# Prologue of a windowed-attention block in another order: early loads of q, half copies on ScalarE, all q rotation ahead of the scores

**Profiler page.** How to read it: one execution, slowest core, us unless ns; L and a number is a source line. 1 busy time by engine, 2 the same in 40 slices (tenths; PEclk the granted TensorE clock), 3 DMA queues, 4 the chain that set the end, 5 groups by cost and what they waited for, 6 DMA issues and landing times.

```text
span 454.8 us, 16823 instructions
## 1 busy us (share of the span) xinstructions
PE 407.8 (90%) x7070; PEld 284.7 (63%) x7070; DVE 300.4 (66%) x765; ACT 276.5 (61%) x487; POOL 209.6 (46%) x265
## 2 busy tenths in 40 slices
PE   4899964549999998999999999999789978999997
PEld 2679962327777776677776777777565534465553
DVE  1241163619999999899998888999465745616233
ACT  2250053948889999899999888778412423152322
POOL 9502126056676666365667666776279030001000
PEclk9795565959999999999999999999989989989999
DMA  6049997654575767575766565455966000000400
GB/s 185 42 183 293 218 257 285 214 184 142 173 224 196 231 205 231 185 229 201 220 209 188 192 192 200 150 184 177 230 222 175 4 0 2 0 19 0 163 20 18
DMA packets 35209, 73.29 MB, mean 161 GB/s; under 512 B 8084, under 2 KB 22061, under 8 KB 34189
## 3 DMA queue, kind: packets, MB, share of 16 engines
q1 hardware_dynamic: 34270, 70.68, 49.6%
q0 software_dynamic: 144, 1.32, 0.8%
q10 hardware_dynamic: 720, 0.22, 0.2%
HBM read 42.24 MB, written 28.84 MB: 156 GB/s over the span
## 4 chain that ended last, share of the span: by engine, by line
PE 82%; issue 8%; DVE 5%; POOL 2%; ACT 1%; DMA 1%; SPq 0%; DVEq 0%; POOLq 0%; ACTq 0%
PE ps L978 21%; PE ps L1001 10%; PE ps L1023 9%; PE ps L983 6%; PE ps L1142 4%; PE ps L1189 4%; PE ps L943 4%; PE ps L1004 3%; PE ps L936 3%; PE ps L1009 2%; PE ps L1084 2%; PE ps L1156 1%; PE ps L1035 1%; PE ps L899 1%; PE ps L924 1%
## 5 line engine op out<-in xcount | busy, mean ns | idle before, releaser
L978 PE MATMUL ps<-slabs 128*32 128x401 f32 x528 | 117.8, 512 | 22.1 <-POOL slabs L597 20.7
L978 PE MATMUL ps<-prb,slabs 128*32 128x401 f32 x494 | 113.6, 515 | 0.0
L1388 DVE CUSTOM_DVE_ANT_0 scn<-ps,con 128x401 f32<-128x401 f32 x120 | 64.6, 571 | 32.5 <-PE ps L983 32.2
L776 ACT ACTIVATE exb<-scn,lowest 128x401 f32<-128x401 f32 x120 | 74.2, 621 | 10.7 <-DVE lowest L1388 10.6
L983 PEld LDWEIGHTS ps<-con,slabs 128*32 128x32 f32 x960 | 42.9, 112 | 49.1 <-issue 48.2
L590 POOL TENSOR_TENSOR slabs<-con,qrot 128x192 f32<-128x192 f32 (+4 forms) x67 | 30.6, 460 | 81.1 <-DVE slabs L1378 75.2
L1378 DVE COPY_PREDICATED slabs<-con,zt 128x1152 f32<-128x1152 int32 x41 | 67.0, 1634 | 0.1
L983 PE MATMUL ps<-con,slabs 128*32 128x128 f32 x960 | 61.1, 276 | 1.1 <-issue 1.1
L765 ACT ACTIVATE prb<-slabs 64x1169 f32<-64x1169 f32 x40 | 47.2, 1180 | 13.7 <-DVE slabs L1378 13.0
L1001 PE MATMUL ps<-con,exb 128*128 128x128 f32 x360 | 49.3, 281 | 0.5 <-DVE pm L1413 0.3
L1023 PE MATMUL ps<-pm,slabs 128*32 128x78 f32 (+19 forms) x2720 | 48.8, 221 | 0.2 <-DVE osel L1422 0.2
(11 more groups left out here) (171 smaller groups left out, 700.9 us busy)
## 6 DMA issues: line engine op xcount, KB each, us to landing
slabs<-zsl SPq DMA_DIRECT2D x40, 539.5 KB, 3.9
zsl<-uv SPq DMA_DIRECT2D x44, 484.5 KB, 4.4
ebs<-zsl SPq DMA_DIRECT2D x4, 539.5 KB, 7.8
slabs<-kimd SPq DMA_DIRECT2D x2, 881.7 KB, 12.4
vimd<-vimg SPq DMA_DIRECT2D x1, 1612.0 KB, 5.5
xt<-x_in SPq DMA_DIRECT2D x8, 200.0 KB, 6.7
slabs<-combd SPq DMA_DIRECT2D x1, 1600.0 KB, 6.6
kimd<-prb SPq DMA_DIRECT2D x1, 1596.0 KB
```

Of the source, the lines that this page charges most:

```text
L776: nc.scalar.activation(v(ex[x & 1], a, (1, NC3)), v(scn, (x & 1) * NB * NC3 + a, (1, NC3)), ACT.Exp, scale=-1.0, bias=lowest[:, NB * (x & ...
L978: mm(bank(g, (1, NC3), parts=TW, p0=TW * i), w, v((kt, kh)[b & 1][x & 1], b // 2 * C, (1, NC3)), start=first, stop=False, skip_group_check ...
L1388: nc.vector.tensor_tensor_reduce(v(scn, i * NC3, (1, NC3)), bank(g, (1, NC3)), cv("pos"), 1.0, 3e38, ALU.add, ALU.min, lowest[:, i:i + 1]) ...
```

**Old kernel.**

| | us |
|---|---|
| median of 3 runs (lowest, highest) | 455.65 (455.31, 457.43) |
| the profiled execution | 456.58 |
| its span, first to last instruction | 454.8 |
| PE busy in the span | 407.8 |
| DVE / ACT / POOL busy | 300.4 / 276.5 / 209.6 |
| moved by DMA | 73.29 MB |

**Computes.**

```python
qkv = xt @ w_qkv.T + b_qkv
q, k, v = jnp.split(qkv, 3, axis=2)
q = (q * scale).reshape(B, L, HEADS, c1).transpose(0, 2, 1, 3)
k_w = windows(k)                       # unfold, 17*17 rows, channels and positions mixed as the reshape has it
v_w = windows(v)
attn = jnp.einsum('bhnc,bhnlc->bhnl', q, k_w)
attn = jax.nn.softmax(attn, axis=-1)
attn = attn * mask_w[:, None]
out = jnp.einsum('bhnl,bhnlc->bhnc', attn, v_w)
out = out @ w_proj.T + b_proj
```

**Modification.**

- DVE copies k to `kx` before it copies q to `qn`.
- `qb[0]` becomes a buffer of its own and `qb[1]` is `xln`. POOL zeroes `qb[0]` right after `kx`, and `qb[1]` after qy. The second edges go to `exb` and `sv[0]`.
- `q_load` takes the engine that issues it. For c = 0, SP issues groups 0 and 1 before the second edges, ACT issues groups 2 and 3 between zslab(2) and zslab(3). For c = 1, SP issues the groups one by one between the loads and stores that stood in a row, all four ahead of the v image.
- The two `qhalf` DMAs are gone. POOL zeroes the pads of `qhalf` after the zslabs; ACT fills it from the PSUM banks, two copies for each chunk (`half_of_q`), after DVE's copy of the same chunk.
- PE does zturn(0), q_turn(0), zturn(1), q_turn(1) to q_turn(3), where it did all four chunks and then both zturns. DVE's four copies stand around edge_difference(1). The first scores also wait for `qhalf_copied`.
- POOL does the masks of columns 0 and 1 before its waits; `spread` waits for its own chunk of q alone; boundary(0) stands between the spreads.
- ACT does exps(0) before zt_copy(2), zt_copy(3) and slab(2); half_of_q(1) to (3) stand after slab(1). PE waits for the last of the zt copies after scores(1), not before it.

```diff
--- before.py
+++ after.py
@@ -67,6 +67,7 @@
 VD = (3, 3, 3, 3)
+QRB = (0, 1, 2, 3)
 NATB = (7, 6, 7, 7)
@@ -223,7 +224,6 @@
         qn = frot
-        qb = [xln]
         qy = ebd
@@ -246,18 +246,18 @@
         kx = prb[:, 0:KIMX]
-        qb.append(sb("qb2", NCC * XE))
+        qb = [sb("qb0", NCC * XE), xln]
         kprod = [xt[:, i * NCC * SZ:(i + 1) * NCC * SZ] for i in range(3)]
         gk = [[v(scn, i * GX0 * (PS + 1), (1, GX0 * (PS + 1))) for i in range(2)],
-              [v(sv[0], i * (GX - GX0 * (PS + 1)), (1, GX - GX0 * (PS + 1))) for i in range(2)]]
+              [v(exb, 0, (1, GX - GX0 * (PS + 1))), v(sv[0], 0, (1, GX - GX0 * (PS + 1)))]]
         wq2, wqr, wk, wv, wp = sb("wq2", 2 * C), sb("wqr", C), sb("wk", C), sb("wv", C), sb("wp", C)
 
-        gv, gv_own = zt, qb[1]
+        gv, gv_own = zt, qb[0]
         qhalf = kimg
...
         rw, b1s, b2s = sb("rw", E8), sb("b1s", E8), sb("b2s", C)
-        w1s, w2s = [qb[1][:, i * E8 * C:(i + 1) * E8 * C] for i in range(2)]
+        w1s, w2s = [qb[0][:, i * E8 * C:(i + 1) * E8 * C] for i in range(2)]
         mean_w = sb("mean_w", C)
@@ -284,7 +284,7 @@
             zslab zt_ready zt_copied
-            qhalf_in slab_copied w_ready inj_ready kt_half kt_turned scores_done shifted exps pt_done mask_ready masked inner_out
+            pads_zero qhalf_copied slab_copied w_ready inj_ready kt_half kt_turned scores_done shifted exps pt_done mask_ready masked inner_out
             kh_zero kh_copied eb_red av_done o_used fd_ready
@@ -346,6 +346,17 @@
 
+        def q_load(eng, c, g):
+            if c < 2:
+                eng.wait_ge(S["qb_zero"], c + 1)
+                eng.wait_ge(S["qn_out"], 16)
+            else:
+                eng.wait_ge(S["kmul"], XC * (c - 1))
+            for cc in range(*GROUPS[g]):
+                n = NCC - cc
+                eng.dma_start(v(qb[c & 1], cc * XE, (1, XE), parts=8 * n),
+                              dv(qd, cc * L + c * XE, (0, n), (HC * L, 8), (1, XE))).then_inc(q_in[c & 1], 16)
+
         def live(cc):
@@ -447,17 +458,6 @@
                 load_skewed(sp, ZORDER[n], sk[n & 1], K * ZORDER[n], zskewed[n & 1])
-
-            def q_load(c, g):
-                if c < 2:
-                    sp.wait_ge(S["qb_zero"], 2)
-                    sp.wait_ge(S["qn_out"], 16)
-                else:
-                    sp.wait_ge(S["kmul"], XC * (c - 1))
-                for cc in range(*GROUPS[g]):
-                    n = NCC - cc
-                    sp.dma_start(v(qb[c & 1], cc * XE, (1, XE), parts=8 * n),
-                                 dv(qd, cc * L + c * XE, (0, n), (HC * L, 8), (1, XE))).then_inc(q_in[c & 1], 16)
 
@@ -473,18 +473,15 @@
             zk_load(1)
+            q_load(sp, 0, 0)
+            q_load(sp, 0, 1)
             edges_in(sp, 1)
-            for g in range(len(GROUPS)):
-                q_load(0, g)
             zk_store(2)
             zk_store(3)
-            sp.wait_ge(S["qr_copied"], NQ)
-            sp.wait_ge(S["zslab"], NZK)
-            for i in range(2):
-                sp.dma_start(v(qhalf, 0, (1, SZ * YP), parts=HB, p0=HB * i), v(qrot, 0, (1, SZ * YP), parts=HB, p0=HB * (1 - i))
-                             ).then_inc(S["qhalf_in"], 16)
             zk_load(2)
+            q_load(sp, 1, 0)
             zk_load(3)
+            q_load(sp, 1, 1)
 
@@ -502,18 +499,18 @@
             store(1)
+            q_load(sp, 1, 2)
             load(0)
             load(1)
-            for g in range(len(GROUPS) - 1):
-                q_load(1, g)
+            q_load(sp, 1, 3)
             sp.wait_ge(S["v_copied"], NQ)
...
                 c, g = divmod(i + 7, XC)
-                if c < NXC:
-                    q_load(c, g)
+                if i and c < NXC:
+                    q_load(sp, c, g)
                 if 2 <= i:
@@ -579,11 +576,12 @@
             gp.memset(kx, 0.0).then_inc(S["kx_zero"], 1)
-            pool.wait_ge(S["qy_ready"], NQ)
-            for i in range(2):
-                gp.memset(qb[i][:], 0.0).then_inc(S["qb_zero"], 1)
+            gp.memset(qb[0][:], 0.0).then_inc(S["qb_zero"], 1)
 
             def spread(x):
+                if x % 10 == 0:
+                    pool.wait_ge(S["qr_copied"], x // 10 + 1)
+                    pool.wait_ge(S["qhalf_copied"], 2 * (x // 10 + 1))
                 if x >= 2:
@@ -616,16 +614,21 @@
             pool.wait_ge(S["consts"], 16)
-            pool.wait_ge(S["qr_copied"], NQ)
             mask(0)
             mask(1)
-            pool.wait_ge(S["qhalf_in"], 32)
+            pool.wait_ge(S["qy_ready"], NQ)
+            gp.memset(qb[1][:], 0.0).then_inc(S["qb_zero"], 1)
+            pool.wait_ge(S["zslab"], NZK)
+            gp.memset(v(qhalf, 0, (1, 7)), 0.0).then_inc(S["pads_zero"], 1)
+            gp.memset(v(qhalf, 7 + SZ, (YP, SZ - 1), (1, YP - SZ)), 0.0).then_inc(S["pads_zero"], 1)
+            gp.memset(v(qhalf, SZ * YP - 8, (1, 8)), 0.0).then_inc(S["pads_zero"], 1)
             spread(0)
+            boundary(0)
             spread(1)
+            pool.wait_ge(S["dk_ready"], 1)
+            boundary_mul(2)
+            boundary(1)
             pool.wait_ge(S["dk_ready"], 2)
-            boundary_mul(2)
-            boundary(0)
-            boundary(1)
             for i in range(SZ + 2):
@@ -738,6 +741,8 @@
             zslab(2)
+            q_load(act, 0, 2)
+            q_load(act, 0, 3)
             zslab(3)
@@ -752,8 +757,14 @@
 
-            zt_copy(0)
-            zt_copy(1)
+            def half_of_q(k):
+                act.wait_ge(S["qr_copied"], k + 1)
+                if k == 0:
+                    act.wait_ge(S["pads_zero"], 3)
+                for i in range(2):
+                    nc.scalar.activation(v(qhalf, 10 * k * YP + 7, (YP, 10), (1, SZ), parts=HB, p0=HB * i),
+                                         bank(QRB[k], (SZ, 10), (1, SZ), parts=HB, p0=HB * (1 - i)), ACT.Copy
+                                         ).then_inc(S["qhalf_copied"], 1)
 
@@ -785,16 +796,24 @@
 
+            zt_copy(0)
             half_blocks(0)
+            half_of_q(0)
+            zt_copy(1)
             slab(0)
             slab(1)
+            for k in range(1, NQ):
+                half_of_q(k)
             half_blocks(1)
-            zt_copy(2)
-            zt_copy(3)
             for i in range(SZ):
-                if i + 2 < SZ:
+                if 1 <= i and i + 2 < SZ:
                     slab(i + 2)
                 exps(i)
+                if i == 0:
+                    zt_copy(2)
+                    zt_copy(3)
+                if i == 0:
+                    slab(2)
                 if 0 <= i - 1:
@@ -936,11 +955,11 @@
                 last.then_inc(S["qy_ready"], 1)
-            pe.wait_ge(S["qy_copied"], NQ)
-            for k in range(NQ):
-                pe.wait_ge(S["v_copied"], k + 1)
+            def q_turn(k):
+                pe.wait_ge(S["qy_copied"], NQ)
+                pe.wait_ge(S["v_copied"], QRB[k] + 1)
                 for x in range(10 * k, 10 * k + 10):
-                    last = mm(bank(k, (1, SZ), off=SZ * (x % 10)), cv("ident", (1, C), off=C - x), v(qy, x, (SZ, SZ)),
+                    last = mm(bank(QRB[k], (1, SZ), off=SZ * (x % 10)), cv("ident", (1, C), off=C - x), v(qy, x, (SZ, SZ)),
                               start=True, stop=True, skip_group_check=True)
@@ -956,7 +975,10 @@
             zturn(0)
+            q_turn(0)
             zturn(1)
+            for k in range(1, NQ):
+                q_turn(k)
 
@@ -965,6 +987,7 @@
                             pe.wait_ge(S["qr_copied"], NQ)
+                            pe.wait_ge(S["qhalf_copied"], 2 * NQ)
                         else:
@@ -1195,6 +1218,7 @@
                     zturn(3)
+                if i == 1:
                     pe.wait_ge(S["zt_copied"], 3 * NZK)
@@ -1328,23 +1352,24 @@
             dve.wait_ge(S["normed"], NQ)
+            dve.wait_ge(S["k_copied"], NQ)
+            dve.wait_ge(S["kx_zero"], 1)
+            nc.vector.tensor_copy(v(kx, PAD * (PS + 1) + PAD + 1, (PS + 1, SZ), (1, SZ)),
+                                  v(kimg, (PAD + 1) * PS + PAD, (1, SZ), (PS, SZ))).then_inc(S["kx_copied"], 1)
             for k in range(NQ):
...
                                         -HC ** -0.5, ALU.add, ALU.mult).then_inc(S["qn_copied"], 1)
-            dve.wait_ge(S["k_copied"], NQ)
-            dve.wait_ge(S["kx_zero"], 1)
-            nc.vector.tensor_copy(v(kx, PAD * (PS + 1) + PAD + 1, (PS + 1, SZ), (1, SZ)),
-                                  v(kimg, (PAD + 1) * PS + PAD, (1, SZ), (PS, SZ))).then_inc(S["kx_copied"], 1)
             for k in range(NQ):
...
             dve.wait_ge(S["zero_buf"], 10)
-            for k in range(NQ):
+
+            def copy_q(k):
                 dve.wait_ge(S["qr_ready"], k + 1)
-                nc.vector.tensor_copy(v(qrot, 10 * k * YP + 7, (YP, 10), (1, SZ)), bank(k, (SZ, 10), (1, SZ))
```

(4 more changed lines are left out.)

**Estimate beforehand.** The prediction took two PE idle stretches before about 104 us, a serial hand-over and SP's queue order, as the target: 8.35 + 8.5 + 1.7 = 18.5 us, 18.3 by DVE's shift, giving 437.4 us, range 434.3 to 445.0.

**Effect.** Change in run time: -3.9%.

| | before | changed |
|---|---|---|
| median, 4 runs each on one chip (us) | 455.48 | 437.42 |
| lowest, highest | 455.16, 457.43 | 436.25, 440.48 |
| span of the profiled execution | 454.8 | 436.1 |

The ratio is 0.9605, with a 95% interval of 0.9549 to 0.9662: 18.1 us less, where 18.3 were forecast. The two together say some 17 us.

A forecast was written before the change was run, and what follows sets the result against it.

The forecast's parts named there:

- The first hole: PE idle 10.54 us before the first scores; without the qhalf DMAs scores(0) moves from 74.75 to 66.4, 8.35 us won.
- kx first, early q: Before scores(0): kx leaves 3.3 us earlier, gaining 3 us of DMA time; q buffer 0 lands at 49 to 50.
- the second hole: PE idle 10.14 us before scores(2); scores(0) to scores(2) shrinks from 22.8 to 14.3 us, 8.5 won.
- exps(0) first: ACT's column-0 exponentials before zt_copy(2), (3): PE waits in zturn(3), costing 1.0 to 1.5 us, paid back at turn_probs(0).
- The second buffer of q: SP's last group issued at 72 to 75, landing 3.2 us on, at 77.5 to 78; scores(2) at 80.7.
- My own sign of being right: At POOL's boundary product: no wait for q above 2 us if the forecast holds.
- The clock: At scores(2), mostly at half clock before: with PE hardly idle ahead of it, 1.7 us comes back.
- The loop: Loop over image columns: same PE time per column, ending some 18 us earlier.
- R2: Rival: PE's rotation before scores(0) runs faster, up to 4 us sooner; gain 19 to 21 us, 435.5; chance 0.07.
- R1: Rival: transfers land later, shown by ACT awaiting stores or POOL awaiting q; gain 10 to 14 us, 443.5; chance 0.27.
- R3: Rival: slower, the head start is lost in the column loop to waits for slabs or q, 0.48 us a column; chance 0.03.
- R4: Rival: the change does nothing, both PE idle stretches keep their length; 455.6 us; chance 0.03.

The follow-up runs named there:

- q1_late: Changed kernel with the loads of the second q buffer back in their old places on SP: 450.9 us, ratio 0.9864 to the kernel before.
- qhalf_dma: Changed kernel with the two DMAs of rotated q's half back at their old place in SP's queue: 447.6 us, ratio 0.9819 to the kernel before.
- after_again: The changed kernel measured and profiled once more, unaltered: 440.7 us, ratio 0.9664 to the kernel before.
- q0_sp: Changed kernel with all fifteen loads of the first q buffer on SP behind the second edges, none on ACT: 441.1 us, ratio 0.9677.
- exps_late: Changed kernel with ACT's zt copies and slab(2) back ahead of the exponentials of column 0: 439.5 us, ratio 0.9644.
- q1_act: Changed kernel with the last two groups of the second q buffer issued by ACT after zt_copy(1), not SP: 443.1 us, ratio 0.9696.
- after_short: Changed kernel with DVE's border sum cut from 15 to 3 channels for columns 2 and on: 442.2 us, ratio 0.9696.
- q1_act_vim: q1_act with the 2 MB v image stored at column 20 instead of ahead of the loop: 441.5 us, ratio 0.9672 to the kernel before.

**Why the prediction was right, and where only its sum was.**

The time was 437.4 as forecast, 440.7 on the second measurement; both lie in the range, and both holes shrank by the mechanisms named: q1_late and qhalf_dma, which undo one each, give back 9 and 7 us of the 15.5 that after_again won. But the steps were off in both directions. That they cancelled to the tenth in the first measurement is luck.

- *The first hole*: forecast 8.35 us, scores(0) at 66.4. Measured 9.35, and 7.67 in after_again. The limit behind it was the forecast one in the first profile: slab(1) waited for store 3 (60.03, forecast 60 to 62), and then came the half copies, 0.52 us each, not 0.64. PE's own rotation ended at 61.1 there, at 64.6 in after_again, and then both limits meet. qhalf_dma shows that the DMAs made the hole.
- *kx first, early q*: q in DRAM and the loads on ACT from 38.57 (forecast 39 to 40), q landed by 49.24, when DVE's product starts (forecast 49 to 50). The sum by bytes held. q0_sp shows, though, that I had credited this part to the total: it wins 4 us of scores(0) that the second hole takes back. So of the first hole's 8.35 us a part was not the change's to keep, as long as the second buffer of q came when it did.
- *exps(0) first*: forecast 1.0 to 1.5 us lost in zturn(3), paid back. Measured 0.37 and 1.45, and no difference in the time (exps_late).
- *The second buffer of q*: the term that failed. I had scores(2) at 80.7, it came at 81.94 and 82.64. The last loads were issued from 73.11 (forecast 72 to 75) until 75.03, and POOL went on at 79.25: 4.2 us to landing, where I had taken 3.2. In after_again they were issued until 76.23, and POOL went on 3.55 us later. The v image right behind them does not explain it: in exps_late, with the image there too, it was 2.9. From scores(0) to scores(2) it was 16.5 and 15.6 us, not 14.3. My own sign of being right, no wait of POOL for q above 2 us, did not come: it was 6.42 and 5.19.
- *The clock*: forecast 1.7 us back, with PE "hardly idle". It was idle 4.86 and 2.72 us, and scores(2) took 4.4 and 4.5 us, against 4.63 before: 0.1 to 0.2 came back. The 1.7 was there to have: in q1_act, without the idle time, turn_probs(1) came 4.6 us after turn_probs(0), where the changed kernel took 11.2.
- *The loop* keeps on the whole what it is given: 15.9 us at turn_probs(1), 16.5 at turn_probs(38); in after_again 15.1 and 14.2. Not at every place: at turn_probs(14) the lead had shrunk to 13.7 and 11.9, and it came back at the next column, where the kernel before took 8.42 us and the changed one 6.28 and 5.64. No experiment looked for the cause.
- *The rest*: the epilogue, from turn_probs(38) to the end of the span, took 129.5 us before and 127.3 after. Windows of PE in the kernel before, with the same columns, show the granted clock at 0.91 in two stretches there:

```profile
360.00:380.00 20.00, 17.42 (x87) 0.91 0.00 0
...
400.00:420.00 20.00, 18.94 (x103) 0.91 0.03 11
```

The same part took between 126.7 us (after_short) and 131.2 (qhalf_dma) in the variants, whose epilogues are alike, and qhalf_dma shows the 0.91 in two stretches too; both profiles of the changed kernel show 1.00 from 320 us on. So these 2.2 us lie inside what one kernel's epilogue varies by; most likely they are chance, and they are what made 18.7 us of span out of 16.5.

So the forecast of 18.5 us on PE stands against 14.2 to 16.5 at the end of the loop: 2 to 4 us too many, from the landing of q and the clock. Of the rivals, R2 is refuted: L962 took 4.33 and 12.86 us with transposes in between, 17.19 in place of 17.31. R1 was partly true: half of the second hole did stay, and both of its signs came, ACT waiting 5.15 us for a store ahead of slab(0), which the forecast had as well, and POOL waiting for q, though scores(0) was not late. R3 did not happen as a loss on the whole; its mechanism is real, as q1_act shows (its lead of 4.7 us was gone by column 5, and q1_act_vim puts some 2 us of that down to the q loads behind the v image), but it needs a lead that the changed kernel had not got. R4 is out.

**What to carry to other kernels.**

When two stalls follow one another, ask for each part of a change which of them it reaches: what moves only the first is kept only as far as the second's condition moves too. A queue that issues in order is a schedule; before closing a stall, look at what the queue sends next, since a large transfer that hid in the stall will stand in front of something else. And when a total comes out exact, compare the places along the way, because two terms of opposite sign look like a right sum.

**What the runs showed of the hardware.**

Stretches of forty-column matmuls ran at a granted clock of 0.50 with PE busy throughout (34 to 36 us above), and the moment at which the clock fell differed between executions of one program: from 32 to 34 us it was 1.00 in one and 0.62 on average in the other, and the same eighty instructions took 11.59 and 13.98 us. In after_again an idle gap of 2.72 us was followed by 3 us at half clock, and these came after PE had started again at full clock. In exps_late, after two gaps of 1.1 us, scores(2) started at full clock and took 2.8 us (81.48 to 84.29), where it took 4.5 after the 2.72. I had not expected either: the gap of 2.72 us went with 1.7 us more in the scores behind it.

A load in SP's queue waited for what stood ahead of it. With the 2 MB of the v image ahead of it, q held POOL for 2.40 us in q1_act, for 0.65 us there in q1_act_vim, with the image elsewhere, and for 6.43 us at the image's new place in q1_act_vim.
